# A pre-norm layer of retention and mixture of experts on eight cores: retention regrouped into 64-token chunks, second norm by halves, loads and orders redrawn

## The chip, the cores and the metric

The kernel runs on all 8 cores of one Trainium2 chip. Each core takes 2 of the 16 sequences and runs the same program; the cores share nothing but the weights that they read. The metric is device time in microseconds of the slowest core. The profile's engines are PE (TensorE), PEld (its weight loads), DVE (VectorE), ACT (ScalarE), POOL (GpSimd) and SP (SyncE, which issues DMAs).

## What is computed

One layer on x of shape (16, 512, 128), in float32. Below, the reference cut to its core; `gammas` are 16 decay factors between 0.9 and 0.999, one per head, and a head has 8 columns.

```python
n = layernorm(x)
q, k, v = (n @ wq.T, n @ wk.T, n @ wv.T)          # split into 16 heads of 8
D = where(i >= j, gammas ** (i - j), 0)           # i, j: positions 0..511
y = ((q @ k.T) * D) @ v                           # per head, no softmax
y = (y - mean) * rsqrt(var + 1e-5)                # per sequence and head, over tokens and 8 columns
x = x + (y * gn_w + gn_b) @ wo.T
m = layernorm(x)
probs = softmax(m @ router_w); w, i = top_k(probs, 2)
routed = sum_e combine_e * (silu(m @ w1_e) @ w2_e)            # 8 experts, all computed
shared = sigmoid(m @ shared_gate_w) * ((silu(gate) * up) @ shared_down)
out = x + routed + shared
```

## The kernel before

A core has two sequences s = 0, 1 of four tiles t of 128 tokens. Every engine has its order written out by hand as a list of calls; they meet in semaphores. The eight PSUM banks are shared by a table, `PSUM_PLAN`, that lists the uses of each bank in order: `claim` makes TensorE wait until the use before has been read out (`freed`).

**Start.** SyncE issues 13 loads one after another: x of sequence 0 in two halves, a table with the identity, the qkv weights, `mats` (decay factors and the causal mask), x of sequence 1, `state_decay`, then the weights of the second half of the layer. TensorE multiplies zeros (`keep_warm`) until x is normalized (`stats1`, `mean1`, `var1` on VectorE, `rstd1` on GpSimd, `norm1` on VectorE), then transposes it (`transpose_x`). A projection is three one-pass products of operands split into a rounded part and a rest: `x_high` (ScalarE) and `x_low` (VectorE) make those of x, and `three` issues hi times hi, hi times lo, lo times hi (`project_qk`, `project_kv`). All other products are plain float32, and each shows as two records in the trace.

**Retention.** Queries are scaled by gamma to the power i, keys by gamma to the power -j, relative to the middle of a tile (`q_decay`, `keys_decay`). `mask_q` lays the queries of four heads side by side with zeros elsewhere, so that one product over 32 rows gives the scores of four heads. `scores(s, t, g)` is one product of 32 rows, 128 key columns and 512 moving columns; the four g of a tile lie in four row strips of the array. The 32 results of 128x512 are multiplied by the causal mask and kept in `sm` (`weigh_scores`): 21 on VectorE out of PSUM, 11 by a copy on ScalarE (`raw_scores`) and a multiplication on GpSimd. What earlier tiles give comes from states: `state_sums` adds keys times values of tiles 0 to t-1 (six products of 128x128 a sequence), `states` multiplies by decays, and `values(s, t)` applies the state (one product, line 1121) and then adds 16 products of `sm` (line 1130: 128 rows, 32 output columns, 128 moving columns), which lie in four column strips. Then the group norm over the whole sequence (`gn_stat` to `gn_affine`, `group_norm`), the output projection (`output`), the residual, and the second norm for all four tiles at once (`stats2`, `mean2`, `var2`, `rstd2`, `norm2`, `transpose_x2`, `x2_high`, `x2_low`, `x2_whole`).

**Experts.** For each sequence the router (`logits`, `tanhs`, 14 `route` steps), ten `up` products of three passes (gate, up, eight experts; the rounded weights come from `w1_high` and two `w1_low` of GpSimd), silu on ScalarE, then per tile nine `down` products (line 1183) whose results VectorE (`combine`) and ScalarE (`weigh`) weigh and add, with the sums of all tiles but the last on GpSimd (`total`). SyncE stores the result in five pieces.

The order of TensorE takes sequence 0 ahead of sequence 1 and fills its waits with the other sequence; the experts of sequence 0 begin (`up(0, GATE)`) when the retention of sequence 1 has been issued.

## Time and profile before

| | |
|---|---|
| median of 3 runs | 81.97 us (81.55 to 82.7) |
| the profiled execution | 82.09 us |
| its span on the slowest core (first to last instruction) | 80.3 us |
| spans of the eight cores | 78.7 to 80.3 us |
| busy in the span: PE, DVE, ACT, POOL | 72.0, 60.0, 41.3, 37.8 us |
| records of PE (matmuls, and as many weight loads) | 683 |
| DMA in the span | 3.23 MB |

The prediction compares stretches of one core's trace with what the new lists of calls issue. The stretches are the start up to the first scores at 11.56 us, the retention up to the first expert product at 42.54 us, and the experts up to the end. Rows of a timeline merge like instructions that follow each other: start, length in all, engine, line, operands, count, and in brackets the idle time ahead with what ended it. A record's length holds its latency; what a chain of records costs is the step from start to start.

### The profile page before, as it was taken

The numbers are of one execution on the slowest core, as the hardware profiler recorded it, in microseconds if no ns is written. First come the engines' busy times: TensorE is split into PE (matmuls) and PEld (weight loads), VectorE is DVE, ScalarE is ACT, GpSimd is POOL, SyncE is SP. The second block draws the span as 40 slices with busy tenths as digits, with TensorE's granted clock in tenths as the row PEclk, the third lists the DMA queues.
The fourth block names the chain that finished last, engine by engine and source line by source line (L and its number), as shares of the span: only waits on it lengthen the run. The fifth ranks groups of instructions, "written<-read, shape, count | busy, mean of one in ns | idle before, by whom it ended". The sixth has DMA issues, their size and how long they took to land.

```text
span 80.3 us, 1919 instructions; the slowest of 8 cores (78.7 to 80.3 us)
## 1 busy us (share of the span) xinstructions
PE 72.0 (90%) x683; PEld 55.7 (69%) x683; DVE 60.0 (75%) x225; ACT 41.3 (51%) x100; POOL 37.8 (47%) x49
## 2 busy tenths in 40 slices
PE   4997996929999999999998999999999999999900
PEld 2434883518565758595677888899989888999800
DVE  1455669999997971999976596943999994688950
ACT  6903294939693009390025159945827668444300
POOL 7333045895789940699500020050096620588820
PEclk9999999999999999999999999999999999999999
DMA  1979991000000000000000000000000100010111
GB/s 23 160 219 236 312 288 55 0 4 0 0 8 0 8 0 0 0 4 8 0 0 8 0 0 0 0 0 0 0 12 0 65 0 0 0 65 0 65 37 33
DMA packets 2729, 3.23 MB, mean 40 GB/s; under 512 B 544, under 2 KB 2464, under 8 KB 2720
## 3 DMA queue, kind: packets, MB, share of 16 engines
q1 hardware_dynamic: 2720, 3.12, 14.3%
q8 instruction: 5, 0.08, 0.4%
q14 instruction: 4, 0.03, 0.2%
HBM read 2.59 MB, written 0.52 MB: 39 GB/s over the span
## 4 chain that ended last, share of the span: by engine, by line
PE 65%; DVE 17%; DMA 5%; issue 4%; POOL 2%; ACT 1%; SPq 0%; DVEq 0%; ACTq 0%
PE bank L1183 16%; PE bank L1052 9%; PE bank L1130 8%; PE bank L1054 7%; PE bank L1053 7%; PE bank L1097 7%; DMA xin<-in_x 5%; DVE xn L725 4%; PE bank L1146 2%; POOL rs L427 2%; PE bank L1161 2%; PE bank L1109 2%; DVE res L896 2%; PE bank L1121 2%; DVE accs L896 2%
## 5 line engine op out<-in xcount | busy, mean ns | idle before, releaser
L1183 PEld LDWEIGHTS bank<-w,hh 128*128 128x128 f32 x144 | 17.0, 192 | 0.4
L1183 PE MATMUL bank<-w,hh 128*128 128x128 f32 x144 | 17.1, 275 | 0.0
L440 POOL TENSOR_TENSOR sm<-sm,mats 128x512 f32<-128x512 f32 x11 | 13.8, 1278 | 1.5 <-ACT sm L498 1.5
L762 DVE TENSOR_TENSOR sm<-bank,mats 128x512 f32<-128x512 f32 x21 | 13.5, 680 | 0.5 <-PE bank L1097 0.5
L896 DVE SCALAR_TENSOR_TENSOR res<-bank,cw,res 128x128 f32<-128x128 f32 x26 | 8.9, 344 | 2.5 <-PE bank L1183 2.5
L595 ACT ACTIVATE hh<-bank 128x512 f32<-128x512 f32 x16 | 8.9, 612 | 3.2 <-PE bank L1054 2.8
L456 POOL TENSOR_TENSOR accs<-accs 128x256 f32<-128x256 f32 x7 | 5.2, 736 | 10.9 <-DVE accs L896 6.0
L1097 PE MATMUL bank<-qbd,kT 32*128 32x512 f32 x64 | 9.4, 639 | 0.0
L498 ACT ACTIVATE sm<-bank 128x512 f32<-128x512 f32 x11 | 6.2, 594 | 6.2 <-PE bank L1097 6.1
L1052 PE MATMUL bank<-x2T_hi,w_hi 128*128 128x512 f32 x20 | 8.6, 431 | 0.2 <-issue 0.2
L1130 PE MATMUL bank<-sm,vbd 128*32 128x128 f32 x256 | 8.6, 276 | 0.0
L603 ACT ACTIVATE accs<-bank,cw 128x128 f32<-128x128 f32 x21 | 6.2, 366 | 4.5 <-PE bank L1183 4.4
L1053 PE MATMUL bank<-x2T_lo,w_hi 128*128 128x512 f32 x20 | 7.8, 392 | 0.0
L1054 PE MATMUL bank<-x2T_hi,w_lo 128*128 128x512 f32 x20 | 7.8, 392 | 0.0
L1191 PE MATMUL bank<-idle_in 128*128 128x384 bf16 x23 | 6.6, 456 | 1.1 <-DVE idle_in L903 1.1
L1130 PEld LDWEIGHTS bank<-sm,vbd 128*32 128x32 f32 x256 | 6.5, 109 | 1.5 <-issue 0.8
L539 ACT ACTIVATE qbd<-qt,marks 128x256 f32<-128x256 f32 x12 | 5.6, 501 | 2.7 <-DVE qt L733 2.7
L445 POOL TENSOR_TENSOR grs<-gve,mhalf 128x1 f32<-128x1 f32 x2 | 1.1, 566 | 10.8 <-DVE gve L799 10.8
L896 DVE SCALAR_TENSOR_TENSOR accs<-bank,cw,accs 128x128 f32<-128x128 f32 x17 | 5.8, 342 | 0.0
L1191 PEld LDWEIGHTS bank<-idle_in 128*128 128x128 bf16 x23 | 2.9, 129 | 3.6 <-issue 2.2
L725 DVE TENSOR_SCALAR xn<-xin,mv,rs 128x128 f32<-128x128 f32 x8 | 4.3, 589 | 0.8 <-POOL rs L427 0.8
L427 POOL TENSOR_TENSOR rs<-ve,mhalf 128x2 f32<-128x2 f32 (+1 forms) x3 | 2.4, 812 | 4.7 <-DVE ve L720 4.7
(101 smaller groups left out, 131.3 us busy)
## 6 DMA issues: line engine op xcount, KB each, us to landing
hh<-in_w SPq DMA_DIRECT2D x1, 640.0 KB, 7.2
w<-in_w SPq DMA_DIRECT2D x1, 576.0 KB, 7.0
out<-res SPq DMA_DIRECT2D x3, 128.0 KB, 1.7
xin<-in_x SPq DMA_DIRECT2D x2, 128.0 KB, 2.9
xin<-in_x SPq DMA_DIRECT2D x1, 256.0 KB, 5.6
wqkv<-in_wqkv SPq DMA_DIRECT2D x1, 192.0 KB, 4.0
mats<-in_mats SPq DMA_DIRECT2D x1, 192.0 KB, 4.3
state_decay<-in_decay SPq DMA_DIRECT2D x1, 192.0 KB, 5.6
```

What stands on the lines that cost most here:

```text
L440: nc.gpsimd.tensor_tensor(weighed(s, t, g), weighed(s, t, g), rep(causal, HQ), ALU.mult).then_inc(pool_s, 1)
L595: nc.scalar.activation(out, bank("up", s, n)[:, :], ACT.Silu).then_inc(act_silu, 1)
L725: last = nc.vector.tensor_scalar(xn[:, s, t, :], xin[:, s, t, :], mv1[:, s, t, 0:1], rs1[:, s, t:t + 1], ALU.subtract, ALU.mult)
L762: nc.vector.tensor_tensor(weighed(s, t, g), bank("s", s, t, g)[:, :].rearrange("p (h i) -> p h i", h=HQ), rep(causal, HQ), ALU.mult).then_ ...
L896: nc.vector.scalar_tensor_tensor(acc, y, w, acc, ALU.mult, ALU.add).then_inc(dve_moe, 1)
L1052: nc.tensor.matmul(out, w_hi, x_hi, start=True, stop=False)
L1053: nc.tensor.matmul(out, w_hi, x_lo, start=False, stop=False)
L1054: return nc.tensor.matmul(out, w_lo, x_hi, start=False, stop=True)
L1097: nc.tensor.matmul(bank("s", s, t, g)[:, :].rearrange("p (h i) -> p h i", h=HQ), tile(kT[rows, s, :], t), qbd[rows, s, :, t * P:t * P + P] ...
L1130: last = nc.tensor.matmul(bank("y", s)[rows, t * P:t * P + P], vbd[:, s, t, h, rows], weighed(s, t, q)[:, h, :], start=(t == 0 and h == 0) ...
L1183: last = nc.tensor.matmul(tile(bank("down", s, t, g), n), tile(hh[:, s, e, :], t), tile(w2, e), start=True, stop=True)
L1191: nc.tensor.matmul(banks[WARM_BANK][:, 0:3 * P], idle_in[:, 0:P], idle_in[:], start=True, stop=True)
```

## The change

- **Scores by pairs of tiles.** `scores(s, p)` makes all scores of tiles 2p and 2p+1, but inside chunks of 64 tokens only: 16 products of 32 rows, 64 key columns and 256 moving columns. Chunk c = 0 writes PSUM partitions 0 to 63, c = 1 partitions 64 to 127 of the same bank, so that a product lies in one of four row strips and one of two column halves. `weigh_scores` now has 16 results of 128x512 in all, 13 on VectorE and 3 by ScalarE and GpSimd. `sm` has a place for every pair, so nothing waits for `pe_y` any more.
- **States.** What lies outside a chunk comes from states in 64 columns (each half of the heads in its own 64 partitions): `state_sums(s, p)` and `states(s, p)` for each pair, and `carried(s, p)` applies them (6 and 14 products of 64 rows, 64 output and 64 moving columns). Pair 1 uses nested sums: the sum of pair 0 for both its tiles, and sums inside the pair.
- **Values.** `values(s, t)` is 32 products of 64 rows, 32 output and 64 moving columns, the chunks in the two row halves and in two banks. Group norm reads two banks, in twice as many instructions of half the width.
- **Products on rounded parts first.** `project_qk_high`, `up_high` issue the two passes that need only the rounded part; the third follows in `project_qk_low`, `up_low`.
- **First norm of sequence 1** moves from VectorE to ScalarE (`norm1` with a bias from `minus1` and `bias1`), and `clear_v(1)` from ScalarE to GpSimd. One of the two `w1_low` moves to VectorE.
- **Second norm by halves:** `mean2`, `var2`, `rstd2`, `transpose_x2`, `x2_high`, `x2_low`, `x2_whole` once for each pair of tiles.
- **Loads.** The identity is loaded by ScalarE's queue; `mats` takes over the rest of that table and grows to 400 columns; `state_decay` grows to 512 columns; SyncE waits for x of sequence 1 before it issues the expert weights.
- **Orders.** All five lists and `PSUM_PLAN` are written anew; 19 `keep_warm` products stay of 23.

The core of the diff:

```diff
-STATES = NT - 1
-SMS = 3
+HALVES = 2
+CHUNK = 64
+CHUNKS = P // CHUNK
+STATES = ((0, 1, 1), (2, 3, 3, 2, 3))
...
-    (0, 0, 0), (0, 0, 1), (0, 0, 3), (0, 1, 0), (0, 1, 2), (0, 2, 0), (0, 3, 0), (1, 1, 0), (1, 1, 1), (1, 2, 0),
-    (1, 2, 3),
+    (0, 0, 3), (1, 0, 3), (1, 1, 1),
...
-            load(marks[:], ident_d, ident_loaded)
             load(wqkv[:], wqkv_d, wqkv_loaded)
             load(mats[:], mats_d, mats_loaded)
             load(xin[:, 1].rearrange("p (h n) c -> p h n c", n=2), x_v[1], x_loaded[2])
-            load(state_decay[:], decay_d, tables_loaded)
+            load(state_decay[:], decay_d.rearrange("p (n c) -> p n c", c=CHUNK), tables_loaded)
+            sp.wait_ge(x_loaded[2], 16)
             load(w1, w1_d, w1_loaded)
...
+            def bias1():
+
+                pool.wait_ge(ln1_minus, 1)
+                pool.wait_ge(ln1_rstd, 3)
+                nc.gpsimd.tensor_tensor(nb1[:], nm1[:], rs1[:, SEQ - 1], ALU.mult).then_inc(ln1_bias, 1)
...
+            def rstd2(s, h):
+                own = slice(2 * h, 2 * h + 2)
+                pool.wait_ge(ln2_var, 2 * s + h + 1)
+                nc.gpsimd.tensor_tensor(rs2[:, s, own], ve2[:, s, own], mhalf[:, own], ALU.pow).then_inc(ln2_rstd, 1)
...
+            def norm1(h):
+                act.wait_ge(ln1_bias, 1)
+                for t in (2 * h, 2 * h + 1):
+                    last = nc.scalar.activation(xn[:, SEQ - 1, t, :], xin[:, SEQ - 1, t, :], ACT.Identity,
+                                                scale=rs1[:, SEQ - 1, t:t + 1], bias=nb1[:, t:t + 1])
+                last.then_inc(act_xn, 1)
...
+                for c in range(CHUNKS):
+                    own = yn[:, h * TWO:h * TWO + TWO].rearrange("p (t c i) -> p t c i", t=2, c=CHUNKS)[:, :, c]
+                    y = bank("y", s, c)[:, 2 * CHUNK * h:2 * CHUNK * h + 2 * CHUNK].rearrange("p (t i) -> p t i", t=2)
+                    last = nc.scalar.activation(own, y, ACT.Identity, scale=gab[:, s, 0:1], bias=gab[:, s, 1:2])
+                last.then_inc(act_yn, 1)
...
-            clear_v(1)
+            load_ident()
+            wqkv_high()
             x_high(0, 0)
-            wqkv_high()
             x_high(0, 1)
             mask_q(0, 0, 0)
+            mask_q(0, 0, 1)
...
+            def w1_low(n):
+                dve.wait_ge(act_w1hi, 1)
+                own = slice(n * 5 * F, n * 5 * F + 5 * F)
+                nc.vector.tensor_tensor(w1_lo[:, own], w1[:, own], w1_hi[:, own].bitcast(f32),
+                                        ALU.subtract).then_inc(dve_w1lo, 1)
...
+            def states(s, p):
+
+                if s == 0 and p == 0:
                     dve.wait_ge(tables_loaded, 16)
-                dve.wait_ge(pe_u, s + 1)
-                nc.vector.tensor_tensor(state_m[:, s], bank("u", s)[:, 0:STATES * C].rearrange("p (t c) -> p t c", t=STATES),
-                                        state_decay[:], ALU.mult).then_inc(dve_state, 1)
+                dve.wait_ge(pe_u, 2 * s + p + 1)
+                first, n = 3 * p, 3 + p
+                u = bank("u", s, p)[:, 0:CHUNK * n].rearrange("p (n c) -> p n c", n=n)
+                last = nc.vector.tensor_tensor(state_m[:, s, first:first + n], u, state_decay[:, first:first + n], ALU.mult)
+                if p:
+                    last = nc.vector.tensor_tensor(state_m[:, s, 7], u[:, 3], state_decay[:, 7], ALU.mult)
+                last.then_inc(dve_state, 1)
...
+            def project_qk_high(s, h):
 
                 if s == 0:
                     pe.wait_ge(dve_wlo, 1)
-                pe.wait_ge(dve_xlo, 2 * s + h + 1)
+                pe.wait_ge(act_xhi, 2 * s + h + 1)
                 claim("qk", s, h)
                 for n in range(2):
-                    cols = slice(n * C, n * C + C)
-                    last = three(two(bank("qk", s, h), n), wqkv_hi[:, cols], wqkv_lo[:, cols], two(xT_hi[:, s], h),
-                                 two(xT_lo[:, s], h))
+                    out, cols = two(bank("qk", s, h), n), slice(n * C, n * C + C)
+                    nc.tensor.matmul(out, wqkv_hi[:, cols], two(xT_hi[:, s], h), start=n == 0, stop=False,
+                                     skip_group_check=True)
+                    nc.tensor.matmul(out, wqkv_lo[:, cols], two(xT_hi[:, s], h), start=False, stop=False,
+                                     skip_group_check=True)
+
+            def project_qk_low(s, h):
+
+                pe.wait_ge(dve_xlo, 2 * s + h + 1)
+                for n in range(2):
+                    last = nc.tensor.matmul(two(bank("qk", s, h), n), wqkv_hi[:, n * C:n * C + C], two(xT_lo[:, s], h),
+                                            start=False, stop=True, skip_group_check=True)
                 last.then_inc(pe_qk, 1)
...
-            def scores(s, t, g):
-
-                if t % 2 == 0 and g == 0:
-                    pe.wait_ge(dve_k, 2 * s + t // 2 + 1)
-                    for ready in latest([mask_kept(s, t // 2, n) for n in range(HQ)]):
-                        pe.wait_ge(*ready)
-                claim("s", s, t, g)
-                rows = slice(32 * g, 32 * g + 32)
-                nc.tensor.matmul(bank("s", s, t, g)[:, :].rearrange("p (h i) -> p h i", h=HQ),
-                                 tile(kT[rows, s, :], t), qbd[rows, s, :, t * P:t * P + P], start=True,
-                                 stop=True).then_inc(pe_s, 1)
...
+            def scores(s, p):
+
+                pe.wait_ge(dve_k, 2 * s + p + 1)
+                for ready in latest([mask_kept(s, p, n) for n in range(HQ)]):
+                    pe.wait_ge(*ready)
+                for t in range(2):
+                    for c in range(CHUNKS):
+                        own = slice((2 * p + t) * P + c * CHUNK, (2 * p + t) * P + c * CHUNK + CHUNK)
+                        for g in range(NQ):
+                            if t == 0 and c == 0:
+                                claim("s", s, p, g)
+                            rows = slice(32 * g, 32 * g + 32)
+                            out = bank("s", s, p, g)[c * CHUNK:c * CHUNK + CHUNK, t * HQ * CHUNK:t * HQ * CHUNK + HQ * CHUNK]
+                            last = nc.tensor.matmul(by_head(out), kT[rows, s, own], qbd[rows, s, :, own], start=True,
+                                                    stop=True)
+                            if t == 1 and c == CHUNKS - 1:
+                                last.then_inc(pe_s, 1)
...
+            def state_sums(s, p):
+
+                for h in range(p + 1):
+                    pe.wait_ge(act_v, 2 * s + h + 1)
+                    pe.wait_ge(dve_kt, 2 * s + h + 1)
+                claim("u", s, p)
+
+                def add(at, n, half, start, stop):
+                    keys = slice(0, CHUNK if half else P)
+                    for r in range(2):
+                        rows = slice(64 * r, 64 * r + 64)
+                        out = bank("u", s, p)[rows, at * CHUNK:at * CHUNK + CHUNK]
+                        ins = nc.tensor.matmul(out.rearrange("p (q h d) -> p q h d", q=2, h=HQ), kt[keys, s, n, rows],
+                                               diag_of(s, n, r, half), start=start, stop=stop, skip_group_check=True)
+                    return ins
+
+                add(0, 2 * p, True, True, True)
+                add(2, 2 * p + 1, True, False, False)
+                add(2, 2 * p, False, False, True)
+                last = add(1, 2 * p, False, False, True)
+                if p:
+                    add(3, 0, False, False, False)
+                    last = add(3, 1, False, False, True)
+                last.then_inc(pe_u, 1)
...
+            def carried(s, p):
+
+                pe.wait_ge(dve_q, 2 * s + p + 1)
+                pe.wait_ge(dve_state, 2 * s + p + 1)
+                if p == 0:
+                    for c in range(CHUNKS):
+                        claim("y", s, c)
+
+                def apply(t, c, n, start):
+                    for r in range(2):
+                        rows, own = slice(64 * r, 64 * r + 64), (t * CHUNKS + c) * CHUNK
+                        nc.tensor.matmul(bank("y", s, c)[rows, t * CHUNK:t * CHUNK + CHUNK], state_m[rows, s, n, :],
+                                         qt[rows, s, own:own + CHUNK], start=start, stop=False, skip_group_check=True)
+
+                t = 2 * p
+                if p:
+                    for c in range(CHUNKS):
+                        apply(t, c, 6, True)
+                        apply(t + 1, c, 7, False)
+                apply(t, 1, 3 * p, p == 0)
+                apply(t + 1, 0, 3 * p + 1, p == 0)
+                apply(t + 1, 1, 3 * p + 2, False)
...
+            def values(s, t):
+
+                p = t // 2
+                if t % 2 == 0:
                     pe.wait_ge(act_v, 2 * s + p + 1)
...
                 for h in range(HQ):
-                    for q in range(NQ):
-                        rows = slice(32 * q, 32 * q + 32)
-                        last = nc.tensor.matmul(bank("y", s)[rows, t * P:t * P + P], vbd[:, s, t, h, rows],
-                                                weighed(s, t, q)[:, h, :], start=(t == 0 and h == 0), stop=(h == HQ - 1),
-                                                skip_group_check=True)
+                    for c in range(CHUNKS):
+                        keys = slice(c * CHUNK, c * CHUNK + CHUNK)
+                        for q in range(NQ):
+                            rows = slice(32 * q, 32 * q + 32)
+                            last = nc.tensor.matmul(bank("y", s, c)[rows, t * CHUNK:t * CHUNK + CHUNK],
+                                                    vbd[keys, s, t, h, rows], weighed(s, p, q)[keys, (t % 2) * HQ + h, :],
+                                                    start=False, stop=(h == HQ - 1), skip_group_check=True)
                 last.then_inc(pe_y, 1)
 
...
+            def up_high(s):
+                for h in range(2):
+                    pe.wait_ge(act_x2hi, 2 * s + h + 1)
+                if s == 0:
+                    pe.wait_ge(pool_w1lo, 1)
+                    pe.wait_ge(dve_w1lo, 1)
+                for n in (GATE, UP):
+                    claim("up", s, n)
+                    nc.tensor.matmul(bank("up", s, n)[:, :], tile(w1_hi, 8 + n), x2T_hi[:], start=True, stop=False)
+                    nc.tensor.matmul(bank("up", s, n)[:, :], tile(w1_lo, 8 + n), x2T_hi[:], start=False, stop=False)
+
+            def up_low(s):
+                for h in range(2):
+                    pe.wait_ge(dve_x2lo, 2 * s + h + 1)
+                for n in (GATE, UP):
+                    nc.tensor.matmul(bank("up", s, n)[:, :], tile(w1_hi, 8 + n), x2T_lo[:], start=False,
+                                     stop=True).then_inc(pe_up, 1)
...
             transpose_x(0, 0)
-            keep_warm(5)
+            keep_warm(4)
+            project_qk_high(0, 0)
+            keep_warm(0)
             transpose_x(0, 1)
-            keep_warm(3)
-            project_qk(0, 0)
+            project_qk_low(0, 0)
             project_kv(0, 0)
+            project_qk_high(0, 1)
             project_kv(0, 1)
-            project_qk(0, 1)
-            scores(0, 0, 0)
-            scores(0, 0, 1)
-            scores(0, 0, 2)
-            scores(0, 0, 3)
-            state_sums(0)
+            project_qk_low(0, 1)
+            scores(0, 0)
+            state_sums(0, 0)
+            state_sums(0, 1)
+            scores(0, 1)
```

The order that this makes. TensorE, from the first scores to the first values, before (names are those of the program: `qbd`, `kT` are masked queries and keys, `sm`, `vbd` weighted scores and values, `marks,xn` a transposition; xN is a count):

```order
L1097 MATMUL bank<-qbd,kT 128x512 x4
L1109 MATMUL bank<-vbd,kt 128x128 x6
L1062 MATMUL bank<-marks,xn 128x128 x2
L1097 MATMUL bank<-qbd,kT 128x512 x4
L1062 MATMUL bank<-marks,xn 128x128 x2
```

and the same place now, where all scores of sequence 0 are issued before anything of sequence 1, and values follow at once:

```order
L1134 MATMUL bank<-qbd,kT 64x256 x16
L1151 MATMUL bank<-vbd,kt 64x64 x20
L1134 MATMUL bank<-qbd,kT 64x256 x16
L1175 MATMUL bank<-qt,state_m 64x64 x6
L1086 MATMUL bank<-ident,xn 128x128 x2
L1201 MATMUL bank<-sm,vbd 32x64 x64
```

In the row of 20, 8 products are of pair 0 and 12 of pair 1. Before, the first values came after two more groups of scores and the projections of sequence 1.

VectorE, from the first weighted scores on, before (`xn` is the first norm of sequence 1):

```order
L762 TENSOR_TENSOR sm<-bank,mats 128x512
L725 TENSOR_SCALAR xn<-xin,mv,rs 128x128 x4
L770 TENSOR_TENSOR state_m<-bank,state_decay 128x384
L686 TENSOR_TENSOR xT_lo<-bank,xT_hi 128x2x128
L762 TENSOR_TENSOR sm<-bank,mats 128x512
```

and now, without the norm and with the states in pieces between the scores:

```order
L778 TENSOR_TENSOR sm<-bank,mats 128x512
L756 TENSOR_TENSOR kT<-bank,mats 128x256
L716 TENSOR_SCALAR nm<-mv 128x4
L778 TENSOR_TENSOR sm<-bank,mats 128x512
L788 TENSOR_TENSOR state_m<-bank,state_decay 128x192
L778 TENSOR_TENSOR sm<-bank,mats 128x512
L788 TENSOR_TENSOR state_m<-bank,state_decay 128x256
L790 TENSOR_TENSOR state_m<-bank,state_decay 128x64
L778 TENSOR_TENSOR sm<-bank,mats 128x512
L693 TENSOR_TENSOR xT_lo<-bank,xT_hi 128x2x128
```

ScalarE has the four instructions of that norm now, after the last mask of sequence 0:

```order
L549 ACTIVATE qbd<-qt,mats 128x256
L519 ACTIVATE xn<-xin,nb,rs 128x128 x2
L506 ACTIVATE xT_hi<-bank 128x2x128
L519 ACTIVATE xn<-xin,nb,rs 128x128 x2
L506 ACTIVATE vbd<-bank 128x4x4x8 x2
```

The second pair stands behind the rounding of the first pair's transposition, so the two halves of sequence 1 arrive at TensorE one after the other.

## Rows read from the trace of the kernel before

**Rows 1.** Busy time by stage (window: length, busy us and records per engine, clock).
```profile
0.00:11.56 11.56, 10.02 (x52) 6.06 (x52) 5.77 (x26) 5.90 (x11) 4.43 (x9) 1.00 0.80 203
11.56:42.54 30.98, 28.42 (x399) 18.84 (x399) 27.26 (x72) 15.14 (x39) 20.30 (x17) 1.00 0.03 10
42.54:80.30 37.76, 33.56 (x234) 30.82 (x234) 26.99 (x128) 20.23 (x53) 13.08 (x23) 1.00 0.05 15
```

**Rows 2.** TensorE in order of time: start us, length us, line, operands, count.
```profile
1.11 4.98 PE L1191 MATMUL bank<-idle_in 128*128 128x384 bf16 x15 [1.11 <-DVE idle_in L903]
...
6.58 0.98 PE L1191 MATMUL bank<-idle_in 128*128 128x384 bf16 x5
7.74 0.44 PE L1062 MATMUL bank<-marks,xn 128*128 128x128 f32 x2 [0.18 <-DVE xn L725]
...
8.54 0.38 PE L1052 MATMUL bank<-xT_hi,wqkv_hi 128*128 128x256 f32 x1
...
11.27 0.28 PE L1054 MATMUL bank<-xT_hi,wqkv_lo 128*128 128x256 f32 x1
...
13.30 1.57 PE L1109 MATMUL bank<-vbd,kt 128*128 128x128 f32 x12 [0.60 <-DVE qt L733]
14.71 0.38 PE L1062 MATMUL bank<-marks,xn 128*128 128x128 f32 x2
...
17.63 0.41 PE L1062 MATMUL bank<-marks,xn 128*128 128x128 f32 x2 [1.47 <-DVE state_m L770]
...
21.47 1.14 PE L1097 MATMUL bank<-qbd,kT 32*128 32x512 f32 x8
22.54 1.08 PE L1130 MATMUL bank<-sm,vbd 128*32 128x128 f32 x32
23.55 0.49 PE L1121 MATMUL bank<-qt,state_m 128*128 128x128 f32 x2
23.97 1.08 PE L1130 MATMUL bank<-sm,vbd 128*32 128x128 f32 x32
...
42.54 0.47 PE L1052 MATMUL bank<-x2T_hi,w_hi 128*128 128x512 f32 x1 [0.22 <-issue]
...
67.23 8.87 PE L1183 MATMUL bank<-w,hh 128*128 128x128 f32 x78
```

**Rows 3.** The same, values product, stretches 22.5 to 22.56 and to 22.74.
```profile
22.54 0.31 PE L1130 MATMUL bank<-sm,vbd 128*32 128x128 f32 x3
...
22.54 0.42 PE L1130 MATMUL bank<-sm,vbd 128*32 128x128 f32 x8
```

**Rows 4.** Groups by line and form: TensorE, VectorE (busy us, mean ns).
```profile
L1130 PE MATMUL bank<-sm,vbd 128*32 128x128 f32 x256 | 8.6, 276 | 0.0
...
L762 DVE TENSOR_TENSOR sm<-bank,mats 128x512 f32<-128x512 f32 x21 | 13.5, 680 | 0.5 <-PE bank L1097 0.5
```

**Rows 5.** VectorE and GpSimd in order of time, 7 to 40 us.
```profile
7.94 0.55 DVE L686 TENSOR_TENSOR wqkv_lo<-wqkv,wqkv_hi 128x384 fp32r<-128x384 f32 x1
...
13.90 3.12 DVE L725 TENSOR_SCALAR xn<-xin,mv,rs 128x128 f32<-128x128 f32 x4
...
26.14 2.48 DVE L762 TENSOR_TENSOR sm<-bank,mats 128x512 f32<-128x512 f32 x4 [0.47 <-PE bank L1097]
...
39.47 1.11 DVE L829 TENSOR_SCALAR x2n<-res,mv,rs 128x128 f32<-128x128 f32 x4
...
14.44 3.72 POOL L440 TENSOR_TENSOR sm<-sm,mats 128x512 f32<-128x512 f32 x3 [0.58 <-ACT sm L498]
```

**Rows 6.** Page, DMA: instruction queue, one issue (KB, us to landing); two issues in time.
```profile
q8 instruction: 5, 0.08, 0.4%
...
xin<-in_x SPq DMA_DIRECT2D x1, 256.0 KB, 5.6
...
2.10 0.43 SPq L384 DMA_DIRECT2D wqkv<-in_wqkv  x1
...
3.04 0.43 SPq L384 DMA_DIRECT2D xin<-in_x  x1
```

533 lines of the change are left out of this document (236 added, 297 removed), and 16 rows, old and new, of the table PSUM_PLAN.

## The prediction

> **What bounds the kernel now.** I read first the busy time by stage [rows 1]. From 11.56 to 42.54 us, the retention, TensorE is busy for 28.42 of 30.98 us and VectorE for 27.26; from 42.54 on, the experts, TensorE is busy for 33.56 us of 37.76, and the rest is what lies behind its last product: 78 records from 67.23 that last 8.87 us [rows 2], so TensorE ends at 76.1 and the last sums and the store take the 4.2 us to 80.3. So TensorE is the bound in both stages, and VectorE stands close behind it in the first. In TensorE's own timeline [rows 2] the reader sees what its time in the first stage consists of and where it waits: 0.60 us ahead of the state sums, and 1.47 us at 17.63 for a transposition. The second wait comes from VectorE: the four normalizations of sequence 1 take 3.12 us from 13.90, 0.78 each, while GpSimd multiplies scores in the same 3.7 us; four of the same size take 1.11 us at 39.47 [rows 5].
>
> The sum is made against the profiled execution, 80.3 us of span and 82.09 us of device time. I keep the 1.8 us between them. The median of the runs shown is 0.1 us lower than that execution.
>
> **The start.** Before, 24 projection passes run from 8.54, the last starts at 11.27 [rows 2], 0.12 us a pass, and the scores follow at 11.56. They started at 8.54 because the rest of the qkv weights was ready only then (7.94 and 0.55 us) [rows 5], though the second transposition stood at 7.74 [rows 2] and ended near 8.15. Now that subtraction stands ahead of a norm on VectorE, four passes take the place of idle products ahead of the second transposition, and 20 passes of 0.12 follow it: 8.15 + 2.4 = 10.55. That is 1.0 us earlier. VectorE now asks for x of sequence 1 ahead of `q_decay(0, 0)`; that load was issued at 3.04 and took 5.6 us, landing at 8.64 [rows 6]. It is issued one place earlier (the step between issues is 0.47, from 2.10 to 3.04 for two), so it lands near 8.2, while the queries are ready near 8.6. If it does not come earlier, nothing is lost but some tenths. The identity on ScalarE's queue needs to be there by 6.3; I cost it at nothing, and at up to 0.5 if late.
>
> **Scores on TensorE.** A burst of four products of 512 columns costs 1.07 us, from 21.47 to 22.54 [rows 2]. A pair of tiles took two bursts. Now its 16 products of 256 columns lie in 8 places of the array, two in each, which is 512 columns in each: one burst. Four bursts instead of eight save 4.3 us. If the column halves do not run side by side, nothing is saved. I take the full gain, because the trace shows four row strips side by side in this very product and four column strips in the values.
>
> **Values on TensorE.** 16 products, 32 records, cost 1.01 us, from 22.54 to 23.55 [rows 2]. The fine stretches [rows 3] show how: three records have started by 22.56, that is within 0.02 us of the first, and eight by 22.74; so four run at once; with rounds of about 0.11 us there is some 0.14 of lead for the change of shape (8 x 0.11 + 0.14 = 1.01). Now a tile has 64 records of half the width in 8 places: 8 rounds of 0.055, 0.44 us. Leads are shared where two tiles follow each other, which leaves six: 8 x 0.44 + 6 x 0.14 = 4.4 us for 8.1. That saves 3.7. The bounds: no gain, if the row halves exclude each other (16 rounds of 0.055), and a loss if starting a record is what costs (a rival below).
>
> The Trainium skill speaks against narrower products: TensorEngine Tiling (Array Packing), Instruction Overhead, puts about 60 cycles of overhead on each matmul and advises against splitting a dimension that is small already. By it a record of 64 columns costs a tile of the array hardly less than one of 128, and the saving of 3.7 us would fall to an estimated half. The trace shows 0.055 a round only as half of 0.11, so it does not settle this.
>
> **States.** Before, a `state_sums` cost 1.41 us (13.30 to 14.71) and each applied state 0.42 (23.55 to 23.97, of which 0.2 is lead) [rows 2]: 2 x 1.41 + 6 x 0.42 = 5.3. Now there are 20 couples of 64-column products a sequence, 0.11 us each for two records if both halves run together: 4.4 us, and about 12 changes of shape at 0.17: 6.4 in all. That costs 1.1 us. If the two halves of a couple run one behind the other it costs 5.5. I take the first, by the same row that shows strips side by side. The same page of the Trainium skill, Gotcha 1, says that row tiles cannot write one PSUM bank at the same time; the two halves of an applied state do write one bank, and by that rule an estimated 2.1 us would come on top. No row here shows such a pair.
>
> **VectorE.** Eight weighings fewer at 0.62 (four in 2.48 us) [rows 5] save 5.0, the normalizations 3.1. `w1_low` costs 0.9 (0.55 for 384 columns, now 640) [rows 5], one more mask 0.3, the cut states, statistics and halves about 1.0. So 27.3 becomes 21.3 us. ScalarE takes on the norm and loses eight copies, GpSimd loses eight multiplications of about 1.2 us (three in 3.72) [rows 5] and takes a clearing: neither was full (15.14 and 20.30 of 30.98) [rows 1].
>
> **What is late next.** TensorE's work in the retention is 28.4 - 4.3 - 3.7 + 1.1 = 21.5 us. It waited 2.6 us there before. I walked through the new lists with these prices. The 1.47 us goes, since the norm is ready on ScalarE before the transposition is due. New waits are the group statistics of sequence 0, with only the state sums of sequence 1 behind them in TensorE's list (about 0.7), the second norm of sequence 0 ahead of `transpose_x2(0, 0)` (about 1.2: residual, statistics, GpSimd's power, norm, each released by the one before), and some ten waits of 0.1 to 0.2 for masks, keys and weighed scores. That is 2.7 to 3.3; I take 3.8, since a walk leaves small handovers out. The stage takes 25.3 us for 31.0, 5.7 less.
>
> **Experts.** Their products, passes and silus are the same in number. Rounded products first and halves of the norm only rearrange work in a stage where TensorE has no gaps, and what follows the last product is unchanged: nothing. Fewer pauses could give 0.5, a bank that comes free late could cost 0.5.
>
> **Sum:** 80.3 - 1.0 - 5.7 = 73.6 us of span; with 1.8 that is 75.4, and 0.1 less against the median: 75.3 us.
>
> **Rivals.**
> (a) VectorE and the handovers take over. VectorE has 21.3 us of work in a stage of 25.3, and its steps may cost their full 0.680 instead of 0.62 [rows 4, 5] when each waits for a semaphore; `w1_low` may meet GpSimd's own half, as the normalizations did at 0.78 instead of 0.28 each. For: both engines near full. Against: 4 us of room. 13 x 0.06 + 1.6 + 1 us of further waits is 2 to 4 us: 77.3 to 79.2 us.
> (b) The array does not run eight places at once. Then scores and values save nothing, 8.0 us come back, of which the waits of 3.8 hide about 2.5: 75.3 + 5.5 = 80.8 us, no measurable change. For: no row shows both directions at once. Against: each direction alone is shown.
> (c) Slower. Starting a record on TensorE has a price of its own that width does not lower. Values go from 256 records [rows 4] to 512, 8.6 us / 256 = 0.034 us each now. At that price values alone take 17.2 us for 4.4, 12.8 more, and the time is 88 us. It decides from (4.4 + 6.7) / 512 = 0.022 us a record on. Against: three records start within 0.02 us [rows 3]. The Trainium skill, TensorE: Matmul & The Clock Gate, Part 2, has a floor of about 25 ns from start to start; by that rule values would take an estimated 12.8 us and the time would be near 83.7, but the three starts disagree with it for separate strips.
> (d) Fetching instructions. Five fetches bring 0.08 MB for 2 x 683 records [rows 1, 6]; 888 more records (444 matmuls and as many weight loads) need three more, in the busiest part. Each took 0.4% of 16 engines' span over five, 1.0 us. If all showed it would be 3 us: inside (a)'s range.
> (e) The clock. The granted clock is 1.00, the level of 2.4 GHz, in every stage [rows 1], also over the pause of 1.47. At the lower level an idle product takes 0.33 (15 in 4.98 us) instead of about 0.2 (5 in 0.98) [rows 2]. A drop in the thinner retention would cost 1 to 2 us, again inside (a).
> (f) Better than summed: the waits stay at 2.7 and the leads are shared more widely: 72.5 us.
>
> **Chances.** As summed, 73 to 77.2 us: 0.62. (a) with (d) and (e), 77.2 to 79.2: 0.18. (b), around 80.8: 0.08. (c): 0.04. (f), below 73: 0.08. The range from 72.9 to 79.2 holds the first two. Two per cent, about what can be told from no change, is 1.6 us, so faster means below 80.3: the first two, (f) and a part of (b), 0.90; within, 0.06; slower, 0.04.
>
> **What would show it.** First scores near 10.5 us. A burst of `scores` near 1.07 us and `values` near 0.6 for one tile or 1.05 for two; 1.0 and 2.0 there would be (b), more would be (c). No wait of a microsecond ahead of the transpositions of sequence 1. VectorE busy near 21 us between first scores and first expert product, which starts near 36 us. The stage after it as long as before, 37.8 us. The prediction is wrong if the last is longer, because work in halves left VectorE behind there, or if the values' rounds do not halve.

## The result, and the profile after

The changed kernel takes 79.42 us (median of three runs, 79.37 to 79.43) beside 81.79 us for the kernel before on the same chip (81.55 to 82.7). The ratio is 0.972, with a 95% interval from 0.968 to 0.976: faster, by 2.8%. Forecast were 75.3 us and a range up to 79.2. The sign holds; the gain is 2.4 us where 6.7 were predicted. In some executions one die of the chip runs at a lower clock (a fourth run of the changed kernel took 81.79 us so), and the ratios and the single times below leave those out.

| | before | predicted | after |
|---|---|---|---|
| profiled execution, us | 82.09 | 75.4 | 79.37 |
| its span (slowest core) | 80.3 | 73.6 | 77.1 |
| outside the span | 1.8 | 1.8 | 2.3 |
| first scores on that core | 11.56 | 10.55 | 11.28 |
| first expert product | 42.54 | 36 | 39.97 |
| spans of the eight cores | 78.7 to 80.3 | | 75.1 to 77.1 |

Busy time by stage, kernel after, with the stages cut where those of [rows 1] were (length; then busy us and records of TensorE, weight loads, VectorE, ScalarE, GpSimd; clock; DMA share; GB/s):

```profile
0.00:11.28 11.28, 8.64 (x47) 5.67 (x47) 6.00 (x31) 4.20 (x10) 4.44 (x9) 1.00 0.63 148
11.28:39.97 28.69, 23.77 (x843) 19.07 (x842) 21.25 (x65) 12.48 (x34) 13.15 (x13) 1.00 0.15 37
39.97:77.10 37.13, 33.81 (x240) 30.92 (x234) 27.09 (x133) 19.91 (x57) 13.54 (x24) 0.98 0.05 16
```

VectorE's 21.25 us in the retention are those of the forecast (21.3). The experts take 37.1 us, 0.6 less than before. The stage between is 28.7 us where 25.3 were predicted: 3.4 of the 3.5 us by which the span was missed. TensorE's timeline in that stage, where [rows 2] showed before (start, length, line, operands, count, wait ahead of it and who ended it):

```profile
7.80 0.38 PE L1097 MATMUL bank<-xT_hi,wqkv_hi 128*128 128x256 f32 x1 [1.17 <-DVE wqkv_lo L693]
...
11.28 1.12 PE L1134 MATMUL bank<-qbd,kT 32*64 32x256 f32 x32
12.33 1.82 PE L1151 MATMUL bank<-vbd,kt 64*64 64x64 f32 x40
14.09 1.12 PE L1134 MATMUL bank<-qbd,kT 32*64 32x256 f32 x32
15.13 0.56 PE L1175 MATMUL bank<-qt,state_m 64*64 64x64 f32 x12
15.63 0.44 PE L1086 MATMUL bank<-ident,xn 128*128 128x128 f32 x2
16.00 0.71 PE L1201 MATMUL bank<-sm,vbd 64*32 64x64 f32 x47
18.65 1.04 PE L1201 MATMUL bank<-sm,vbd 64*32 64x64 f32 x81 [1.94 <-issue]
19.62 0.39 PE L1097 MATMUL bank<-xT_hi,wqkv_hi 128*128 128x256 f32 x1
...
25.14 1.07 PE L1201 MATMUL bank<-sm,vbd 64*32 64x64 f32 x84
27.82 0.69 PE L1201 MATMUL bank<-sm,vbd 64*32 64x64 f32 x44 [1.61 <-issue]
...
29.86 0.38 PE L1211 MATMUL bank<-gmv,avg 128*128 128x2 f32 x2 [0.22 <-DVE gmv L807]
30.48 1.82 PE L1151 MATMUL bank<-vbd,kt 64*64 64x64 f32 x40 [0.23 <-ACT sm L506]
32.23 0.56 PE L1175 MATMUL bank<-qt,state_m 64*64 64x64 f32 x12
32.72 0.86 PE L1201 MATMUL bank<-sm,vbd 64*32 64x64 f32 x64
33.51 1.25 PE L1217 MATMUL bank<-wo,yn 128*128 128x128 f32 x8
...
37.39 0.44 PE L1224 MATMUL bank<-ident,x2n 128*128 128x128 f32 x2 [0.70 <-DVE x2n L852]
38.04 0.85 PE L1201 MATMUL bank<-sm,vbd 64*32 64x64 f32 x64 [0.21 <-issue]
```

Three things are to be seen. The bursts did what was forecast for the scores (11.28 to 12.33: 1.05 us for a pair) and the states. The values did not quite: a single tile takes 0.79 us (32.72 to 33.51). And twice TensorE stops in the middle of one tile's values, for 1.94 and 1.61 us, with no semaphore in sight. "Issue" says that nothing in the trace released it. All its inputs are there: neighbours of the same tile have run.

The pauses fall together with something that the DMA rows show. The page counts the instruction queue at nine packets where [rows 6] had five, and the DMA views of three short stretches, 11.3 to 16.2, 16.2 to 16.5 and 25.0 to 25.3 us, show when the first and third of them are read (kernel after, core 0; packets, MB, share of 16 engines):

```profile
q8 instruction: 9, 0.15, 0.8%
```

```profile
q1 hardware_dynamic: 776, 0.94, 79.2%
q14 instruction: 1, 0.01, 0.7%
```

```profile
q8 instruction: 1, 0.02, 20.4%
```

```profile
q8 instruction: 1, 0.02, 29.2%
```

So no packet of that queue is read before 16.2, one begins between 16.2 and 16.5, and the first pause ends at 18.65, 2.2 to 2.5 us after it; another begins in 25.0 to 25.3, and the second pause ends at 27.82, 2.5 to 2.8 us behind it. Over the eight cores a pause ends 2.2 to 3.0 us after its packet begins. Between the two pauses, in the window from 17.5 to 27.5 us, TensorE has 251 products and 251 weight loads, 502 instructions, to which the waits come that the profile doesn't count:

```profile
17.50:27.50 10.00, 7.56 (x251) 6.56 (x251) 5.68 (x14) 3.02 (x9) 4.18 (x4) 1.00 0.01 3
```

The reading to be tested (F): TensorE's instructions arrive in pieces of 16 KB, a fixed number of instructions each; values consume them faster than a piece arrives; and the first of these pieces is read late on this core, because the expert weights, which SyncE now issues only when x of sequence 1 has landed, occupy the DMA engines until then (79% of them in the stretch above). The issue rows of SyncE's queue, of the kernel after:

```profile
8.48 0.33 SPq L388 DMA_DIRECT2D hh<-in_w  x1
...
10.75 0.43 SPq L388 DMA_DIRECT2D w<-in_w  x1
```

The second of these loads takes 6.1 us and lands at 16.85. On the other cores, too, a pause stands at the same two places: the first is 0.54, 0.55, 1.66, 0.55, 1.37, 0.82 and 0.27 us on cores 1 to 7, a mean of 0.96 with core 0's; the second is 1.06 to 1.61, a mean of 1.37. The core with the longest first pause is the slowest of the eight. Counted from the start of the program, the two stand behind 212 and behind 463 products on all eight cores. In the kernel before, the first packet is read at 21.4 to 22.3 us, long after its loads have landed (near 13 us).

### The profile page after: what moved, and what is told of

The parts are those of the page before. It is cut to its first block, busy times and chain, and to the rows that moved or that the text cites. A ratio compares the mean times of both kernels' runs of the same rounds, so it can differ in the third digit from the quotient of the medians.

```text
span 77.1 us, 2786 instructions; the slowest of 8 cores (75.1 to 77.1 us)
## 1 busy us (share of the span) xinstructions
PE 66.2 (86%) x1123; PEld 55.7 (72%) x1123; DVE 54.3 (70%) x228; ACT 36.6 (47%) x100; POOL 31.1 (40%) x46
## 3 DMA queue, kind: packets, MB, share of 16 engines
q1 hardware_dynamic: 2576, 3.10, 16.2%
## 4 chain that ended last, share of the span: by engine, by line
PE 72%; DVE 10%; DMA 6%; issue 6%; ACT 1%; SPq 1%; DVEq 0%
PE bank L1265 17%; PE bank L1201 8%; DMA wqkv<-in_wqkv 6%; PE bank L1076 6%; PE bank L1077 6%; PE bank L1078 6%; PE bank L1134 6%; PE bank L1151 5%; PE bank L1175 3%; PE bank L1097 2%; PE bank L1217 2%; PE bank L1231 2%; DVE res L919 2%; DVE accs L919 2%; PE bank L1224 2%
## 5 line engine op out<-in xcount | busy, mean ns | idle before, releaser
L1265 PE MATMUL bank<-w,hh 128*128 128x128 f32 x144 | 17.5, 275 | 0.0
L1201 PE MATMUL bank<-sm,vbd 64*32 64x64 f32 x512 | 7.1, 224 | 3.8 <-issue 3.8
L1201 PEld LDWEIGHTS bank<-sm,vbd 64*32 64x32 f32 x512 | 5.7, 105 | 5.3 <-issue 5.0
L778 DVE TENSOR_TENSOR sm<-bank,mats 128x512 f32<-128x512 f32 x13 | 8.8, 683 | 0.0
L424 POOL TENSOR_SCALAR qbd<-qt,mats 128x256 f32<-128x256 f32 x4 | 3.8, 967 | 8.9 <-DVE qt L750 8.9
L1076 PE MATMUL bank<-x2T_hi,w_hi 128*128 128x512 f32 x16 | 7.0, 437 | 0.0
L460 POOL TENSOR_TENSOR rs<-ve,mhalf 128x2 f32<-128x2 f32 x4 | 2.8, 707 | 7.9 <-DVE ve L845 7.9
L1273 PE MATMUL bank<-idle_in 128*128 128x384 bf16 x19 | 4.9, 426 | 1.1 <-DVE idle_in L926 1.1
L750 DVE TENSOR_TENSOR qt<-bank,mats 128x256 f32<-128x256 f32 x4 | 1.7, 425 | 4.2 <-PE bank L1106 4.2
L1134 PE MATMUL bank<-qbd,kT 32*64 32x256 f32 x128 | 4.5, 386 | 0.0
L549 ACT ACTIVATE qbd<-qt,mats 128x256 f32<-128x256 f32 x9 | 4.1, 499 | 0.9 <-DVE qt L750 0.8
```

Of the source, the lines that this page charges most:

```text
L778: nc.vector.tensor_tensor(weighed(s, p, g), by_head(bank("s", s, p, g)[:, :]), rep(causal, 2 * HQ), ALU.mult).then_inc(dve_s, 1)
L1076: nc.tensor.matmul(out, w_hi, x_hi, start=True, stop=False)
L1134: last = nc.tensor.matmul(by_head(out), kT[rows, s, own], qbd[rows, s, :, own], start=True, stop=True)
L1201: last = nc.tensor.matmul(bank("y", s, c)[rows, t * CHUNK:t * CHUNK + CHUNK], vbd[keys, s, t, h, rows], weighed(s, p, q)[keys, (t % 2) * H ...
L1265: last = nc.tensor.matmul(tile(bank("down", s, t, g), n), tile(hh[:, s, e, :], t), tile(w2, e), start=True, stop=True)
L1273: nc.tensor.matmul(banks[WARM_BANK][:, 0:3 * P], idle_in[:, 0:P], idle_in[:], start=True, stop=True)
```

## The experiments

Eleven runs were made in three groups, each group on one chip beside the kernel before (81.99, 81.91 and 81.7 us).

### Loads without SyncE's wait

```
-            sp.wait_ge(x_loaded[2], 16)
             load(w1, w1_d, w1_loaded)
```

> The changed kernel without SyncE's wait for x of sequence 1, so that the 1.4 MB of expert weights are issued from 3.5 us on instead of from 8.5 us. Theory F (TensorE runs out of instructions in the values products, and the fetch of the next 16 KB of instructions comes late): the first fetch packet starts at 16.3 us on the slowest core while the weights are still landing (until 16.8 us). With the weights landed by about 14 us the packet starts near 14.5, the first gap in values (1.94 us in the profile of the changed kernel) falls to 0.5 to 1.0, the second gap (1.61 us) stays, and the time falls by 0.5 to 1.2 us. Rival B (the gap is a conflict of the row halves or of banks, or a wait for scores): the gap stays at 1.9, the time does not move, or rises by some tenths because the weights meet x of sequence 1.

Measured: 77.49 us (77.42 to 77.54), ratio to before 0.947 (0.938 to 0.956). The first weights are issued at 3.56 instead of 8.48 us. TensorE's timeline of core 0, whose first scores start at 11.54, later than in the kernel after:

```profile
16.26 1.48 PE L1200 MATMUL bank<-sm,vbd 64*32 64x64 f32 x128
17.67 0.39 PE L1096 MATMUL bank<-xT_hi,wqkv_hi 128*128 128x256 f32 x1
...
25.59 0.69 PE L1200 MATMUL bank<-sm,vbd 64*32 64x64 f32 x44 [1.33 <-issue]
...
33.70 0.35 PE L1200 MATMUL bank<-sm,vbd 64*32 64x64 f32 x16 [0.50 <-issue]
```

128 products in one row: the first pause is gone, here and on the other seven cores. The first instruction packet is now read earlier (DMA view of 12.5 to 14 us on that core):

```profile
q8 instruction: 1, 0.02, 4.0%
```

The second pause stays, and one of 0.2 to 0.8 us stands behind 713 products on seven of the cores (it did on six before the wait was left out). The gain is more than expected, 1.9 us, and the spans explain the size: their mean over the eight cores falls from 75.8 to 74.8, by 1.0, which is the mean first pause (0.96); the slowest core falls by 1.9 (77.1 to 75.2), since it had the longest.

### Loads later still, and both kernels again on one chip

The decisive counter-test holds the same loads back much longer, behind the state sums of sequence 0:

```
-            sp.wait_ge(x_loaded[2], 16)
+            sp.wait_ge(pe_u, 2)
             load(w1, w1_d, w1_loaded)
```

> The changed kernel, but SyncE holds the expert weights and the tables behind them back until the state sums of sequence 0 are done on TensorE (near 14.1 us) instead of until x of sequence 1 has landed (8.5 us). The weights are not needed before ScalarE rounds them near 28 to 30 us, so they are still in time. Theory F (an instruction piece that starts to be read while the bulk loads are landing comes late): with the loads early the first piece was read from 12.6 to 14.5 us, so it should now be there before the loads begin, and the first gap of TensorE in values(0, 0), 1.94 us on core 0 with the loads at 8.5, is under 0.3 us; the second piece is then read while the second load lands (16.5 to 22 us), so the second gap, 1.6 us, stays or grows up to 2.5. The time lies between the kernel with early loads and the changed kernel, 77.5 to 79.4 us. Rival T (the first gap comes from TensorE's distance to its own instructions alone, and early loads won their time otherwise, by cheaper semaphores or earlier tables): the first gap is 1.3 to 2 us as in the changed kernel, and the time is 79.4 us or more.

> The kernel with early loads once more, on the chip on which the changed kernel runs too. If the gain of leaving out SyncE's wait is real, it is 77.3 to 77.8 us and 1.5 to 2.0 us below the changed kernel; if it was the chip or the day, the two are within 0.5 us.

> The changed kernel itself, unaltered, as the measure for the two beside it: 79.2 to 79.6 us. A first gap between 0 and 2 us from core to core, the larger the later its instruction piece begins to be read.

Measured: later loads 77.65 and 77.67 us; early loads 77.61 and 77.98; the changed kernel 79.08 and 79.38 (ratio to before 0.977, 0.964 to 0.989). So the gain of 1.4 to 1.6 us is no matter of the chip, and loads that start 5.6 us *later* than the changed kernel's win as much as loads that start 4.9 us earlier. Of the three times tried only the one between is bad. The eight cores of each profiled execution show it (us; means, and in brackets the range):

| | weights issued (core 0) | first packet begins | pause behind 212 products | behind 463 | span |
|---|---|---|---|---|---|
| changed | 8.5 | 14.9 (14.2 to 16.3) | 0.96 | 1.37 | 75.8 |
| changed again | 8.5 | 14.8 (14.1 to 15.7) | 0.90 | 1.40 | 75.6 |
| early loads | 3.6 | 13.3 (12.6 to 14.5) | 0 | 1.43 | 74.8 |
| early again | 3.6 | 13.8 (13.1 to 14.7) | 0.04 | 1.37 | 74.9 |
| later loads | 14.0 | 13.6 (12.5 to 14.3) | 0.07 | 0.94 | 74.8 |

The packet that is missing behind 212 products begins, on average over the cores, 2.7 us after TensorE has passed the product 126 places earlier in the changed kernel, and 1.0 us after it with early loads. On core 7 of the kernel with later loads (issue of the weights at 14.18 us), TensorE:

```profile
15.98 1.48 PE L1201 MATMUL bank<-sm,vbd 64*32 64x64 f32 x128
22.22 0.28 PE L1097 MATMUL bank<-xT_hi,wqkv_hi 128*128 128x256 f32 x1 [1.51 <-issue]
...
24.54 1.07 PE L1201 MATMUL bank<-sm,vbd 64*32 64x64 f32 x84
25.89 0.69 PE L1201 MATMUL bank<-sm,vbd 64*32 64x64 f32 x44 [0.28 <-issue]
```

The first pause is gone, as F says (0.3 us are left on two cores), and on cores 4 to 7 a new one of 0.42 to 1.51 us stands where no kernel had one, behind 337 products, in the projections of sequence 1. The next instruction packet was read while the weights were landing (DMA view of 18.0 to 18.6 us on that core):

```profile
q1 hardware_dynamic: 390, 0.17, 97.8%
q8 instruction: 1, 0.02, 21.6%
```

From the new pause to the next (window of 21.5 to 25.7 us) TensorE counts 126 products and 125 weight loads, half of what lay between the two pauses of the kernel after:

```profile
21.50:25.70 4.20, 3.40 (x126) 2.64 (x125) 2.13 (x7) 1.83 (x5) 1.23 (x3) 1.00 0.03 10
```

With the waits, which the profile doesn't count, these come to an estimated 256, and 16 KB for 256 instructions would be 64 bytes each. The new pause ends at 22.22, 3.6 us or more behind the start of its packet, which itself lasts 2.1 us here instead of 0.9 to 1.7 in the kernel after; on cores 4 to 6 the pause ends 2.2 to 2.4 us behind it. So what delays a piece amid loads is mainly that it begins late: 2.1 to 3.1 us after TensorE passed product 212 on these four cores, 0.7 to 1.2 with early loads. The second pause, which I expected to stay or grow, is 1.33 us on cores 0 to 3, and 0.28 to 0.79 on the other four, where the new one had given the next piece time. Rival T is refuted: the first pause hangs on when the loads run.

### Values spread out

In TensorE's list `values(0, 1)` was moved behind the first projections of sequence 1, and `values(0, 2)` ahead of `scores(1, 0)`; once in the changed kernel, once with early loads.

```
             values(0, 0)
-            values(0, 1)
             project_qk_high(1, 0)
             project_kv(1, 0)
             project_qk_low(1, 0)
+            values(0, 1)
...
-            scores(1, 0)
             values(0, 2)
+            scores(1, 0)
             values(0, 3)
```

> The changed kernel with TensorE's list spread out: the projections of the first half of sequence 1 stand between values(0, 0) and values(0, 1), and scores(1, 0) between values(0, 2) and values(0, 3). No instruction is added or removed. Theory F: fewer instructions fall due in a short time, the two gaps (1.94 and 1.61 us) shrink by 0.5 to 1.5 us in all, against about 0.4 us for three more changes of shape; the time falls by 0.3 to 1.2 us. Rival B (conflict inside a values product): the gaps stay with the products and the time rises by 0.4 us.

> Early loads and the spread list of TensorE together. Theory F: the first gap is gone by the early fetch (as it was with early loads alone), the gap of 1.6 us in values(0, 2), (0, 3) falls to 0.7 or less, three more changes of shape cost 0.4: 0.3 to 0.9 us faster than early loads alone (77.5), so 76.6 to 77.2. Rival (the leads and later weights of scores(1, 0) eat it): 77.3 to 78.

Measured: on the changed kernel 77.81 and 78.67 us, ratio to before 0.956 (0.945 to 0.967); with early loads 77.73 us, ratio 0.948 (0.940 to 0.956), where 76.6 to 77.2 had been expected. With early loads the second pause shrinks on core 1 from 1.6 to

```profile
26.21 0.69 PE L1200 MATMUL bank<-sm,vbd 64*32 64x64 f32 x44 [0.76 <-issue]
```

and on average over the cores from 1.43 to 0.66. A pause of 0.56 us appears in `values(0, 0)` on cores 1 and 3. The time is that of early loads alone (77.49): the pauses fell by 0.7 us a core in all, and the rest of the retention, pauses taken off, grew by the same 0.7 (24.7 to 25.4), where I had allowed 0.4 for more changes of shape. On the changed kernel both executions lie below those of the changed kernel (79.08 to 79.43), by 0.4 to 1.6 us, the forecast's direction; but they are two, on another chip, and the interval lies beside one interval of the changed kernel (0.968 to 0.976) and overlaps the other (0.964 to 0.989). A gain there is likely and not shown.

### Idle products cut in four

Same work for TensorE, 57 instruction pairs more ahead of everything. With early loads:

```
-                for _ in range(n):
-                    nc.tensor.matmul(banks[WARM_BANK][:, 0:3 * P], idle_in[:, 0:P], idle_in[:], start=True, stop=True)
+                for _ in range(4 * n):
+                    nc.tensor.matmul(banks[WARM_BANK][:, 0:96], idle_in[:, 0:P], idle_in[:, 0:96], start=True, stop=True)
```

> The version with early loads (no wait of SyncE), and every idle warm-up product of 384 columns cut into four of 96: 57 more products and as many weight loads at the start, none anywhere else. Theory F (the gaps stand where one 16 KB piece of TensorE's instructions ends, so at a count of instructions and not at a place in the program): in the version with early loads the large gap stands behind 84 records of values(0, 2) and values(0, 3); now it stands 57 records earlier, behind about 27 of them. The time moves by less than 1 us either way. Rival B (the gap belongs to what the 85th record waits for, or to a conflict): the gap stays behind record 84.

Measured: one execution, 81.33 us. The pauses moved (core 0):

```profile
16.20 1.40 PE L1200 MATMUL bank<-sm,vbd 64*32 64x64 f32 x118
...
19.54 0.33 PE L1200 MATMUL bank<-sm,vbd 64*32 64x64 f32 x10 [1.94 <-issue]
...
26.76 1.48 PE L1200 MATMUL bank<-sm,vbd 64*32 64x64 f32 x128
28.27 1.09 PE L1133 MATMUL bank<-qbd,kT 32*64 32x256 f32 x25
...
30.49 0.66 PE L1133 MATMUL bank<-qbd,kT 32*64 32x256 f32 x7 [1.13 <-issue]
```

Behind 118 products, no longer 84 or 47, and then in the scores, while `values(0, 2)` and `(0, 3)` run through. A cause in the data, the banks or the values' own code would have stayed in place. Without the 57 products the pauses of all the kernels above stand behind 212, 337, 463, 713 or 839 products from the start of the program, 125, 126 or 250 from one to the next. With the 57 counted in, they stand here behind 340 and 589 on all eight cores, within 3 of 337 and at 126 from 463: the count decides, not the place. I had expected one behind 463; there TensorE didn't have to wait. Nor did I foresee the cost: 3.8 us over early loads. Of it the first two pauses account for 1.94 + 1.13 beside 0 + 1.33, so 1.7 us; and the granted clock of core 0 in the stretch from 18 to 30.2 us was 0.86, behind a pause, where it had stayed at 1.00 in the kernel after:

```profile
18.00:30.20 12.20, 9.79 (x249) 8.10 (x250) 6.55 (x18) 3.06 (x9) 4.18 (x4) 0.86 0.01 3
```

But core 4, whose clock stayed at 1.00, also has a span 3.1 us longer than with early loads (77.3 and 74.2), so the clock isn't what most of the cost comes from. On that core the pauses and the waits for other engines together are 2.4 us longer, and the first scores start 0.6 us later. Why the waits for other engines grew is open.

### Half of the values' products

> The changed kernel with half of each values product left out (two of the four heads of each group: 16 products instead of 32 a tile), so the output is wrong. The array saves 8 times 0.22 us, 1.8 us. Theory F: 512 of TensorE's instructions are gone from the densest part, no gap of a microsecond is left in it, and the time falls by 4 to 5.5 us. Rival B: a gap belongs to every long row of values and stays at about half; the time falls by 1.8 to 3 us. Rival S (every record has a price in starting): the rows of values shorten by half, without gaps being involved: 2.5 to 3 us.

The edit: `for h in range(2)` in `values` for `range(HQ)`. Measured: one execution, 77.12 us; its span is 74.9 on the slowest core, the mean over the cores 73.0 (75.8 in the kernel after). The first pause stays on seven of the cores (0.27 to 1.94 us), the second is gone on all. The page's groups, with half the products, beside 7.1 us and 3.8 in the kernel after:

```profile
L1201 PE MATMUL bank<-sm,vbd 64*32 64x64 f32 x256 | 3.9, 229 | 2.1 <-issue 2.1
```

```profile
L1201 PE MATMUL bank<-sm,vbd 64*32 64x64 f32 x512 | 7.1, 224 | 3.8 <-issue 3.8
```

The values' busy time falls by 3.2 us and their pauses by 1.7, but the time by only 2.3, well short of the 4 to 5.5 that I expected from F. The retention is shorter by 3.0 us on average over the cores (27.7 to 24.7). What took its place are waits for other engines, 2.35 us in four waits where the kernel after has 1.15 in three (core 7 here, core 0 there), and on the slowest core a granted clock of 0.81 from 18.40 to 26.74 us, behind the pause of 1.94:

```profile
18.40:26.74 8.34, 8.03 (x168) 6.97 (x168) 4.51 (x12) 3.07 (x9) 3.11 (x4) 0.81 0.01 4
```

The time alone would fit rival B; that the second pause is gone and not halved speaks for F.

### The kernel before, its values cut to 64 columns

This takes the count of products alone, 512 instead of 256, into the old kernel: four strips, the same work.

```
+                    for i in range(2):
                         for q in range(NQ):
+                            own = slice(64 * i, 64 * i + 64)
...
+                                                    vbd[:, s, t, h, rows], weighed(s, t, q)[:, h, own],
```

> The kernel before, with each values product cut into two of 64 moving columns in the same column strip and over the same 128 rows: 512 records instead of 256 and twice the weight loads, the same array work, no row halves, no second bank. Theory F: a values row of one tile costs 1.0 to 1.2 us as before, but gaps of 0.5 to 2 us without a releaser appear inside the values rows, about 256 instructions of TensorE or a multiple apart, and the time rises by 1 to 4 us. Rival S (a price of 0.034 us for each record): every values row takes 2 us, without gaps, and the time rises by about 8 us. Rival B (the row halves or two banks conflict): nothing changes but some tenths.

Measured: one execution, 83.63 us beside 81.99 of before. A tile of 64 products (core 1):

```profile
22.58 1.10 PE L1132 MATMUL bank<-sm,vbd 128*32 128x64 f32 x64
23.61 0.49 PE L1121 MATMUL bank<-qt,state_m 128*128 128x128 f32 x2
```

is 1.03 us from start to start, where 32 products of twice the width took 1.01 [rows 2]. So the price of a product does halve with its width here, down to 16 rounds of four in 0.9 us, 0.055 each. That refutes rival (c), a fixed price of 0.034 us a record, and shows where the changed kernel's values lose: not by their width, but because eight places at once do not bring twice what four do. Pauses for instructions appear in this kernel too, which has none of the other edits: behind 210 and behind 334 products, 124 apart, up to 0.76 us on cores 3 and 5, and smaller than the 0.5 to 2 that I expected, as on core 1:

```profile
29.22 0.98 PE L1132 MATMUL bank<-sm,vbd 128*32 128x64 f32 x53 [0.35 <-issue]
```

They come to 0.5 us a core on average, where the mean span grew by 1.3 (79.2 to 80.5); the rest wasn't looked into.

### Two tries at the start

With early loads: the qkv weights loaded ahead of the second half of x; and the identity loaded by SyncE, third in its list, instead of by ScalarE.

```
+            load(wqkv[:], wqkv_d, wqkv_loaded)
             load(xin[:, 0, 2:4], x_v[0][:, 1], x_loaded[1])
-            load(wqkv[:], wqkv_d, wqkv_loaded)
```

```
             load(xin[:, 0, 2:4], x_v[0][:, 1], x_loaded[1])
+            load(ident[:], ident_d, ident_loaded)
             load(wqkv[:], wqkv_d, wqkv_loaded)
```

> Early loads, and the qkv weights are loaded ahead of the second half of x of sequence 0. In the changed kernel the first projection waits 1.17 us for the rest of these weights. Theory L (the start is set by that load): the weights land 0.4 to 0.8 us earlier, first scores at 10.6 to 10.9 instead of 11.0 to 11.3, and the time falls by 0.2 to 0.6 us against early loads alone (77.5). Rival: the second half of x is late instead, which delays the second transposition by as much: no change.

> Early loads, and the identity is loaded by SyncE in third place instead of by ScalarE's queue. In the changed kernel device time is 2.3 us above the longest span, before it was 1.8. Theory Q (a second DMA queue costs some tenths outside the span): device time less span falls back to 1.8, while the qkv weights land some 0.4 us later; the time stays within 0.4 us of 77.5. Rival: the 2.3 stays (it comes from the longer program or from how the cores start), and the time rises by 0.2 to 0.5 us.

Measured: 78.53 us at the lowest for the first, and 77.35 and 78.0 for the second, whose ratio is 0.949 (0.938 to 0.960), that of early loads alone. Neither gains; of the first there is only this one time. In its profile the second half of x comes later by what the weights came earlier: on core 7 ScalarE begins to round the weights at 4.21 us instead of 5.56 with early loads alone, and VectorE's statistics of that half begin at 5.54 instead of 4.12. First scores come 1.2 us later on average (12.2 for 11.05 us). In the second, device time stays 2.2 us above the longest span, so theory Q is out.

## Why the prediction was wrong, point by point

**Start: failed.** The step "8.15 + 2.4 = 10.55. That is 1.0 us earlier" took for granted that four passes fit ahead of a second transposition that ends at 8.15, though [rows 5] had the rest of the weights ready only at 8.49 and no row showed how early it could be. They did not fit: the weights landed at 6.6 us, their rounding and subtraction ended at 7.7, and the first pass waited 1.17 us for them at 7.80; the second norm stands behind that subtraction, and the second transposition came at 8.37 and ended at 8.65, and the 20 passes behind it took 2.63 us for 2.4. First scores are at 11.28. Worse, the 11.56 of [rows 2] belongs to core 7, the latest of the eight. Over all cores first scores are at 10.65 to 11.56 before and at 10.59 to 11.40 after, means of 10.95 and 10.99. The kernel's start gained nothing.

**Scores: held.** 1.05 us per pair of tiles, where 1.07 was forecast.

**Values: a mis-sized term.** "8 x 0.44 + 6 x 0.14 = 4.4" rests on rounds of 0.055 us. Width halves as assumed (the cut kernel before), eight places run at once (rival (b) is out), but a round of eight takes 0.08: (0.79 - 0.14) / 8. That is 10 ns a record, where four strips showed 0.055 / 4 = 14. Added up from start to start the eight tiles take 6.8 us, 2.4 more than forecast: 64 x 0.08 + 0.84 is 6.0, and the other 0.8 stands where TensorE waits for instructions: the two interrupted pairs take 1.68 and 1.78 us without their pauses, where an uninterrupted one takes 1.41 (early loads, 16.26 to 17.67), and the tile at 34.70 takes 0.96 for 0.79, at the count of 713 where other cores pause. So 1.6 us is the size of the values, and 0.8 most likely goes with the fetching.

**States: held.** State sums of 1.76 and applied states of 0.50 and 0.96 a sequence make 6.4 us for both, the forecast's sum. The two halves of an applied state write one bank and still cost the price of one: no sign of the rule of the Trainium skill (TensorEngine Tiling (Array Packing), Gotcha 1) by which I estimated 2.1 us more.

**VectorE: held** in its work (21.25 us), and rival (a) is out: the waits for other engines in the stage are 0.22, 0.23 and 0.70, and one of 0.21 at 38.04 has no releaser shown: 1.4 us in all where I took 3.8. That term was too large by 2.4 us, and it is luck that it hides as much of the two that were too small. The move of the norm to ScalarE took away the 1.47 us of [rows 2], as forecast.

**Fetching instructions: the step that failed most.** The sum had no term for it; it was 3.55 us on the slowest core, and some 4.4 with the 0.8 above. Rival (d) did name it: three more packets (four came) at the 1.0 us that a packet lasts, 3 us if all showed, put "inside (a)'s range" and so not added to anything. That this is near 3.55 is chance, for the mechanism is another. What decides is not how many packets there are, but that TensorE can go on only 2.2 to 3.0 us after one begins to be read, whereas the values consume its 256 instructions in less (128 products and their loads in 1.4 us). And that SyncE now issues the expert weights at 8.5 us has no price in the prediction at all; it made the first pause, 1.94 of the 3.55 us.

**Experts: held**, 0.6 us shorter, where 0.5 was allowed. **Outside the span** 2.3 us for 1.8 is open: every variant of the changed kernel shows 2.2 to 2.3, also with half of the values' products, and the cut kernel before 1.8; so it is not the number of TensorE's instructions, and nothing tried here found its cause.

The sum with what was measured on the slowest core: 73.6 + 0.7 (start) + 2.4 (values) + 3.55 (pauses) - 2.4 (waits) - 0.6 (experts) = 77.25 us, beside a span of 77.1.
